# A graph kernel's sort loop: the weights' steps and the keys' transposes spread over turns, one copy moved from ScalarE to VectorE

### What is the reference?

```python
def reference(x, src, dst, ...):
    edge_index = jnp.stack([src, dst])          # 5000 edges, 10000 nodes
    x = _layernorm(x + _L0_gnn_ref(x, W, b, gamma, beta, edge_index), axis=-1)
    x = _layernorm(x + _L1_gnn_ref(x, src, dst, edge_attr_20, edge_weight, edge_attr_3, ...), axis=-1)
    return x

def _L0_gnn_ref(x, W, b, gamma, beta, edge_index):
    ...
    norm = dinv[src] * dinv[dst]
    for l in range(W.shape[0]):                 # 3 layers of 512x512
        h = x @ W[l].T
        agg = jax.ops.segment_sum(h[src] * norm[:, None], dst, num_segments=N) + b[l]
        ...                                     # batch norm
        x = jax.nn.relu(gamma[l] * xn + beta[l])
    return x
```

### What was edited?

The weight step is spread over three turns and done in every fourth one: TensorE in turn 4 + 4n, ScalarE one turn later, VectorE two turns later (`weight_step`). The transposes of one list are made in each odd turn, where both lists' were made in every fourth. The full-width copy `hot_loT` is made by VectorE (`keys`), with a semaphore of its own, `keys_out`, for which the next `turn` and the `look` wait; ScalarE keeps two copies. ScalarE's scaling of the second layer's weights by signs starts in turn 16.

```diff
--- before.py
+++ after.py
@@ -161,6 +161,7 @@
     raw_in, par_in, end_in, plain_in = (m.sem(f"ord_{n}") for n in ("raw_in", "par_in", "end_in", "plain_in"))
     w_in = [m.sem(f"ord_w_in{i}") for i in range(2)]
     hot = [m.sem(f"ord_hot{i}") for i in range(2)]
+    keys_out = m.sem("ord_keys_out")
     turned, turned_out, counted, pre_in, pre_ps = (m.sem(f"ord_{n}") for n in ("turned", "turned_out", "counted", "pre_in", "pre_ps"))
     root, inverses, vec, ranked_nodes = (m.sem(f"ord_{n}") for n in ("root", "inverses", "vec", "ranked_nodes"))
     new_ps, base, look_ps, looked, rank_ps, ranked = ([m.sem(f"ord_{n}{i}") for i in range(2)]
@@ -170,7 +171,11 @@
     cols, colsT, colsT_out, rows_out = (m.sem(f"ord_{n}") for n in ("cols", "colsT", "colsT_out", "rows_out"))
     signs, signed, wt, whi, wlo = (m.sem(f"ord_{n}") for n in ("signs", "signed", "wt", "whi", "wlo"))
     listed = [m.sem(f"ord_listed{i}") for i in range(4)]
-    CH, W_FROM = 10, 4
+    CH = 10
+
+    def weight_step(t, late):
+        n, off = divmod(t - 4 - late, 4)
+        return n if off == 0 and 0 <= n < 2 * C else None
 
     with nc.Block() as block:
         @block.sync
@@ -299,6 +304,10 @@
                 nc.vector.scalar_tensor_tensor(s.junk2[i][t % 2][:], s.ps_look[i][:, 0:NC], 1.0, s.hot_col[i][:, t, :],
                                                ALU.mult, ALU.mult, accum_out=s.pos[i][:, t:t + 1]).then_inc(looked[i], 1)
 
+            def keys(i, q):
+                dve.wait_ge(turned_out, 2 * q + i + 1)
+                nc.vector.tensor_copy(s.hot_loT[i][:, 4 * q * P:4 * (q + 1) * P], s.ps_t[:, 0:4 * P]).then_inc(keys_out, 1)
+
             for i in range(2):
                 nc.vector.memset(s.key[i][:], m.NPAD - 1).then_inc(filled, 1)
             nc.vector.memset(k.eps[:], LN_EPS)
@@ -314,6 +323,7 @@
             heads(1)
             nc.vector.tensor_copy(s.keyf[0][:], s.key[0][:])
             v.link(nc.vector.tensor_copy(s.keyf[1][:], s.key[1][:]))
+            keys(0, 0)
             dve.wait_ge(counted, 1)
             v.link(nc.vector.tensor_copy(s.cnt[0][:], s.ps_cnt[:, 0:NC]))
             nc.vector.tensor_reduce(s.rowsum[0][:, 0:1], s.cnt[0][:], axis=AX.X, op=ALU.add)
@@ -325,6 +335,7 @@
             starts(0)
             v.link(nc.vector.tensor_scalar(s.unt[:], s.unt[:], s.pre[0][:, 1:2], float(SKIP) - 1.0, ALU.add, ALU.add))
             nc.vector.tensor_copy(s.place_node[:], s.unt[:]).then_inc(ranked_nodes, 1)
+            keys(1, 0)
             dve.wait_ge(counted, 2)
             v.link(nc.vector.tensor_copy(s.cnt[1][:], s.ps_rank[0][:, 0:NC]))
             v.link(nc.vector.tensor_scalar(s.flag[:], s.cnt[1][:], 0.0, None, ALU.is_gt))
@@ -342,6 +353,8 @@
             for other in (s.base[0][1], s.base[1][0], s.base[1][1]):
                 nc.vector.tensor_copy(other[:, NC:2 * NC], s.base[0][0][:, NC:2 * NC]).then_inc(inverses, 1)
             starts(1)
+            for i in range(2):
+                keys(i, 1)
 
             dve.wait_ge(par_in, 48 * m.L)
             gamma = k.param[:, 1, :]
@@ -354,8 +367,10 @@
                         advance(i, t)
                     if t >= 1:
                         looks(i, t - 1)
-                if 0 <= t - W_FROM < 2 * C:
-                    n = t - W_FROM
+                if t % 2 == 1 and t // 4 + 2 < G4:
+                    keys(t % 4 // 2, t // 4 + 2)
+                n = weight_step(t, 2)
+                if n is not None:
                     dve.wait_ge(whi, n + 1)
                     nc.vector.tensor_tensor(k.wlo[n // C][:, n % C, :], s.ps_cnt[:], k.whi[n // C][:, n % C, :].bitcast(F32),
                                             ALU.subtract).then_inc(wlo, 1)
@@ -453,7 +468,7 @@
                 c.then_inc(counted, 1)
 
             def turn(i, q):
-                ge(pe, turned_out, 2 * q + i)
+                ge(pe, keys_out, 2 * q + i)
                 for x in range(4):
                     nc.tensor.transpose(s.ps_t[:, x * P:(x + 1) * P], s.hot_lo[i][:, 4 * q + x, :], k.identb[:])
                 for x in range(4):
@@ -479,6 +494,7 @@
                 nc.tensor.matmul(s.ps_rank[i][:, 0:P], k.identb[:], s.mask[:], start=False, stop=True).then_inc(rank_ps[i], 1)
 
             def look(i, t):
+                pe.wait_ge(keys_out, 2 * (t // 4) + i + 1)
                 pe.wait_ge(base[i], t + 1)
                 ge(pe, looked[i], t)
                 wide = s.base[i][0].shape[1]
@@ -504,11 +520,10 @@
                     look(i, t)
                     if t + 1 < ET - 1:
                         new(i, t + 1)
-                if t % 4 == 3 and t // 4 + 2 < G4:
-                    for i in range(2):
-                        turn(i, t // 4 + 2)
-                if 0 <= t - W_FROM < 2 * C:
-                    n = t - W_FROM
+                if t % 2 == 1 and t // 4 + 2 < G4:
+                    turn(t % 4 // 2, t // 4 + 2)
+                n = weight_step(t, 0)
+                if n is not None:
                     pe.wait_ge(signed, C * (n // C + 1))
                     ge(pe, wlo, n)
                     for c in range(C):
@@ -541,8 +556,7 @@
                 at = slice(4 * q * P, 4 * (q + 1) * P)
                 act.wait_ge(turned, 2 * q + i + 1)
                 nc.scalar.copy(s.lo_turned[i][:, at], s.ps_t[:, 0:4 * P])
-                nc.scalar.copy(s.col_turned[i][0:NC, at], s.ps_t[0:NC, 4 * P:8 * P])
-                nc.scalar.copy(s.hot_loT[i][:, at], s.ps_t[:, 0:4 * P]).then_inc(turned_out, 1)
+                nc.scalar.copy(s.col_turned[i][0:NC, at], s.ps_t[0:NC, 4 * P:8 * P]).then_inc(turned_out, 1)
 
             evict(0, 0)
             evict(1, 0)
@@ -556,17 +570,16 @@
                     ge(act, ranked[i], t - 1)
                     nc.scalar.activation(s.junk3[i][t % 2][:], s.ps_rank[i][:, 0:P], ACT.Relu, bias=s.minus1[:, 0:1],
                                          accum_out=s.rank[i][:, t:t + 1]).then_inc(ranked[i], 1)
-                if t % 4 == 3 and t // 4 + 2 < G4:
-                    for i in range(2):
-                        evict(i, t // 4 + 2)
-                if t < 2 * C:
-                    layer, c = divmod(t, C)
+                if t % 2 == 1 and t // 4 + 2 < G4:
+                    evict(t % 4 // 2, t // 4 + 2)
+                if t % 16 < C and t // 16 < 2:
+                    layer, c = divmod(t, 16)
                     act.wait_ge(signs, 1)
                     act.wait_ge(w_in[layer], 16)
                     nc.scalar.activation(s.rawW[layer][:, c, :], s.rawW[layer][:, c, :], ACT.Copy,
                                          scale=k.sgn[:, layer * C + c:layer * C + c + 1]).then_inc(signed, 1)
-                if 0 <= t - W_FROM < 2 * C:
-                    n = t - W_FROM
+                n = weight_step(t, 1)
+                if n is not None:
                     act.wait_ge(wt, n + 1)
                     nc.scalar.copy(k.whi[n // C][:, n % C, :], s.ps_cnt[:]).then_inc(whi, 1)
             for i in range(2):
```

### Where does the old version spend its time?

How to read it: one execution, slowest core, us unless ns; L and a number is a source line. 1 busy time by engine, 2 the same in 40 slices (tenths; PEclk the granted TensorE clock), 3 DMA queues, 4 the chain that set the end, 5 groups by cost and what they waited for, 6 DMA issues and landing times. The chain is left out here.

```text
span 1674.7 us, 24539 instructions
## 1 busy us (share of the span) xinstructions
PE 1324.3 (79%) x7509; PEld 1121.0 (67%) x7509; DVE 1115.0 (67%) x3189; ACT 905.2 (54%) x1789; POOL 902.2 (54%) x788
## 2 busy tenths in 40 slices
PE   4566499998999889999997999995454344999981
PEld 3455388887887768888876888884343334777760
DVE  7247566656556477776856778794877765677772
ACT  3464234444333657676755667652666563556663
POOL 5771467777776478878744432420333342256655
PEclk8788699999999999999998999996666667999995
DMA  2000598878778756777765556636888873256544
GB/s 64 2 2 3 175 311 265 273 241 272 251 243 273 242 193 240 249 247 256 252 210 185 199 183 211 223 112 212 326 320 334 322 302 73 64 101 138 126 102 105
DMA packets 133078, 330.64 MB, mean 197 GB/s; under 512 B 34420, under 2 KB 66828, under 8 KB 130132
## 3 DMA queue, kind: packets, MB, share of 16 engines
q1 hardware_dynamic: 80372, 185.94, 31.5%
q0 software_dynamic: 52576, 143.13, 28.5%
HBM read 166.39 MB, written 167.16 MB: 199 GB/s over the span
## 5 line engine op out<-in xcount | busy, mean ns | idle before, releaser
L1048 PE MATMUL ps_b<-yhi,whi 128*128 128x492 f32 (+1 forms) x960 | 397.5, 414 | 19.6 <-ACT aggT L940 15.0
L1048 PE MATMUL ps_b<-ylo,whi 128*128 128x492 f32 (+1 forms) x960 | 378.4, 394 | 0.0
L1048 PE MATMUL ps_b<-yhi,wlo 128*128 128x492 f32 (+1 forms) x960 | 378.1, 394 | 0.0
L940 ACT COPY aggT<-ps_b 128x492 f32<-128x492 f32 (+1 forms) x240 | 137.9, 575 | 310.0 <-PE ps_b L1048 309.8
L858 DVE BATCH_NORM_STATS2 stat<-aggT 128x6 f32<-128x492 f32 (+1 forms) x240 | 162.0, 677 | 149.5 <-ACT aggT L940 149.4
L700 POOL DMA_INDIRECT rows<-rows_out,node_at x160 | 185.8, 1161 | 106.7 <-ACT rows_out L946 59.3
L1048 PEld LDWEIGHTS ps_b<-yhi,whi 128*128 128x128 f32 x960 | 185.6, 193 | 50.9 <-ACT aggT L940 15.4
L1048 PEld LDWEIGHTS ps_b<-yhi,wlo 128*128 128x128 f32 x960 | 184.2, 192 | 38.4
L1048 PEld LDWEIGHTS ps_b<-ylo,whi 128*128 128x128 f32 x960 | 185.4, 193 | 30.2 <-issue 0.5
L1176 POOL DMA_INDIRECT out<-fin_out,node_at x80 | 79.4, 993 | 186.6 <-DVE fin_out L1245 98.3
L707 POOL TENSOR_TENSOR X<-X,own_row 128x1016 f32<-128x1016 f32 x40 | 96.5, 2415 | 131.4 <-ACT X L924 131.2
(11 more groups left out here) (407 smaller groups left out, 2944.3 us busy)
## 6 DMA issues: line engine op xcount, KB each, us to landing
z<-aggT SPq DMA_DIRECT2D x30, 1016.0 KB, 5.0
z<-aggT SPq DMA_DIRECT2D x30, 984.0 KB, 6.2
x_rows<-R SPq DMA_DIRECT2D x80, 256.0 KB, 4.1
fin_xr<-x_rows SPq DMA_DIRECT2D x20, 1024.0 KB, 9.0
X<-z SPq DMA_DIRECT2D x20, 1016.0 KB
X<-z SPq DMA_DIRECT2D x20, 984.0 KB
x<-fin_x SPq DMA_DIRECT2D x10, 1024.0 KB, 10.9
fin_X<-z SPq DMA_DIRECT2D x10, 1016.0 KB, 14.3
```

Of the source, the lines that this page charges most:

```text
L940: nc.scalar.copy(f.aggT[t % 2][:, j, 0:cols(t)], f.ps_b[j % 2][:, 0:cols(t)]).then_inc(x["copied"], 1)
L1048: o = nc.tensor.matmul(f.ps_b[j % 2][:, 0:n], w[:, c, j * P:(j + 1) * P], y[g % 2][:, c, 0:n], start=(c == 0 and i == 0), stop=(c == C - 1 ...
```

### How fast was the old version?

| | |
|---|---|
| time, median of 3 runs | 1674.76 us (1671.72 to 1677.17) |
| the profiled execution | 1676.42 us, span 1674.7 us, granted clock 0.888 |
| TensorE busy | 1324.3 us (79%) |
| VectorE busy | 1115.0 us (67%) |
| ScalarE busy | 905.2 us (54%) |
| GpSimd busy | 902.2 us (54%) |
| `advance` of the first list starts, turns 4 and 12 | at 40.06 and 88.67 us |
| TensorE's transposes waiting for ScalarE's full-width copy, 34 to 160 us | 13.1 us in 8 times |
| granted clock, 48 to 60 us and 101 to 139 us | 0.61 and 1.00 |

### What was predicted before the run?

The prediction took the sort loop to be bound by a ring between TensorE's look and VectorE's steps. Weights -23, keys +18, copies ahead of the loop +2.5 and clock +7 gave about +4 us: 1679 us, range 1668 to 1691.

### What happened to the run time?

Run time went up by 0.91%.

| | before | after |
|---|---|---|
| time, median of 10 runs each | 1676.31 us (1666.76 to 1684.07) | 1691.35 us (1684.42 to 1696.61) |
| ratio, with its 95% interval | | 1.0091 (1.0066 to 1.0116) |
| the profiled execution's span | 1674.7 us | 1694.5 us |
| first `advance` of turn 1 to that of turn 38 | 34.63 to 147.53 us: 112.9 us | 36.98 to 162.10 us: 125.1 us |
| granted clock printed for these turns | 0.84 | 0.82 (0.80 from 53 us on, see below) |

The changed kernel is slower by 0.91%, some 15 us. The stage behind the sort starts 14.4 us later: 2.35 us came ahead of turn 1 and 12.2 us between turns 1 and 38. So the whole loss lies in the part that was changed. (The two profiled spans differ by 5 us more than that, within the spread of single runs.)

The account below looks back on a forecast made before the run.

Parts of the forecast that it names:

- the mechanism: Sort loop: TensorE's look feeds VectorE's steps, whose end releases the next look; the wait the weights lose, the keys get.
- the clock's share: Sort loop: at the low clock level a stalled turn costs 1.4 us more; 7 us put on that.
- The weights' saving: Eight weight steps in the sort loop cost 26.8 us; with steps one turn apart, 4 kept, about 23 saved.
- the 0.5 us that was kept for each step: Weight steps: some 0.5 us each of TensorE's and VectorE's own work stays.
- The keys' wait: Loop's sixteen key-copy turns: 4.2 us each, an excess of 2.55; 40.8 against 22.8 us, so 18 lost.
- The key copies ahead of the loop: Four key copies ahead of the loop join VectorE's chain: about 2.5 us more.
- The sum: Whole change: -23 + 18 + 2.5 = -2.5 us at a good clock; with 7 for the low clock, about +4.
- The other side: Clock stays high through alternate turns, weights' stretch free of slow turns: about 1666 us; faster by over 0.3% given 0.22.

Follow-up runs that it names:

- run 12: Not a run's number: "in the run 12 of the 16" counts stalled turns in the changed kernel's profiled run; that kernel measured 1691.35 us.

### Why the prediction missed: the mechanism held, the clock's share was too small

The main cause of the loss is that VectorE's copy of the transposed keys stands in the same turn as the transposes and ScalarE's two copies that come before it. VectorE waited 50.8 us there in the loop's sixteen key copies (53.0 with one ahead of the loop), and TensorE's next look waited for VectorE. With the copy moved two turns later and every instruction kept, no key copy in the loop waited (2.2 us were left, ahead of it) and the kernel took 1646.93 us, against 1691.35 for the changed kernel (the kernel before took 1674.25 us beside the first and 1676.31 beside the second).

- **The weights' saving.** The prediction took off 23 us for weight steps whose three parts are a turn apart. The kernel before with that part of the change alone had a loop (turns 1 to 38) of 86.7 us in place of 112.9, 26.2 less, and took 1649.14 us. A turn with VectorE's subtraction took 1.70 us against 1.65 for a plain one, so the 0.5 us that was kept for each step was too much.
- **The keys' wait.** The prediction said that the wait that the weights lose goes to the keys, sixteen times, with stalled turns (those with a key copy) of 4.2 us at a good clock. The shortest measured 4.26. At full clock four turns are 2 x 4.26 + 1.70 + 1.64 = 11.9 us, against 9.5 with both lists transposed in every fourth turn: 2.4 more in each of 8 groups, 19 us; forecast 18. That the length is the chain of transposes, two ScalarE copies and one VectorE copy is shown by the run with VectorE's copy put first: a stalled turn was shorter by 1.1 us (4.26 to 3.16), which is what the two ScalarE copies take one behind the other.
- **The key copies ahead of the loop.** Forecast 2.5 us; turn 1 began 2.35 us later.
- **The clock, the step that failed.** The prediction allowed 7 us for TensorE's lower clock in the stalled turns. With the weights' part alone the 37 turns took 86.7 us at a mean clock of 0.98; in the changed kernel they took 125.1 us, at 0.80 from 53 us on (the profile's clock is not reliable ahead of 51 us). Of these 38.4 us 19 are the longer turns at full clock, so some 19 are left for the clock, nearly three times the 7. That is a remainder, but the turns themselves bear it out: the stalled turns' mean of 5.27 us over the 4.26 at full clock gives 16 us, and the turns between them, up to 2.13 us against 1.64 to 1.70, give near 5: 21 together, 2 more than the remainder. The term was 1.4 us a stalled turn at the low level, and 7 us of it stands for 5 turns of 16; the prediction gave no reason for so few. In the run 12 of the 16 were over 4.26 us, and at the low level one took 5.88, so 1.6 more. The low clock goes with the stalls and not with the spreading: with the copy two turns later and all else spread alike it was 0.91.
- **The sum.** -26.2 + 19 + 19 + 2.35 = +14 us, where the second 19 is that remainder, and the next stage began 14.4 us later; the forecast was -23 + 18 + 7 + 2.5, about +4. The measured median, 1691.35 us, lies just over the top of the range, 1691.
- **The other side.** A high clock through the alternate turns would have given 1666 us. No run of the changed kernel came near it; the lowest of ten was 1684.42.

That the price is the wait and not the copy itself is shown too: with its input ready, a copy of 0.69 us on VectorE lengthened two turns by 0.12 us together (3.42 against 3.30), where VectorE otherwise idles some 0.45 us in a plain turn. And the wait doesn't come of spreading: with transposes and weights spread and all three copies on ScalarE the kernel took 1652.58 us.

The three copies read one PSUM buffer of 2 KB in each partition, and they run one after the other in every version. The Trainium skill, "PSUM — Partial Sum Buffer", section "PSUM bank collisions raise a hardware error", says that two engines must not touch one bank in the same partitions at once, two readers included. No run here tried that, so this case doesn't show it; by that rule moving a copy to a second engine takes work off the first but can't shorten the chain while the buffer is one bank. In every version here semaphores keep the copies apart, so the traces show the chain and not what a collision would do: with VectorE's copy first, ScalarE waited for it instead (12.0 us in 9 times for each list).

### What carries over to other kernels?

An engine that a tight ring passes through must not be given a step whose input is made in the same turn: count the chain from the producer's last instruction of that turn, and put the consumer as many turns later as the chain is long. Here the same copy cost no more than 0.12 us two turns later and 2.6 us (4.26 against 1.65) in the same turn, before the clock; one turn later was not tried. A change made of two parts is best timed as two: here one part was worth 26 us of the loop and the other lost 38. Even with the copy two turns later the whole change took 1646.93 us, hardly under the 1649.14 of the weights' part alone, so nearly all of its worth lies in that part.

### What did the hardware show beside that?

Against the kernel with the weights' part of the change alone, TensorE's lower clock cost about as much as the longer turns themselves, some 19 us each (the clock's as a remainder). The pair of matmuls of one look took 0.64 us in a stretch granted 1.00 and 1.14 us in the changed kernel's slow stretches, as here, behind 2.28 us of idleness (timeline of the changed kernel, PE):

```profile
122.40 1.14 PE L501 MATMUL ord_ps_look<-ord_base,sel 128*128 128x240 f32 x2 [2.28 <-DVE ord_junkb L304]
```

The levels are 1.2 and 2.4 GHz, and a stretch's clock between 0.5 and 1.0 is a mixture of the two. In the changed kernel TensorE sat idle 2.2 to 2.6 us in every second turn, and the clock kept falling and rising (0.50 to 1.00 in the stalled turns). With the weights' part alone its transposes waited up to 1.8 us for ScalarE, but once in four turns, and the clock was 0.98; with stalled turns cut to 3.2 us it was 1.00 from 60 to 100 us. The Trainium skill, "TensorE: Matmul & The Clock Gate", Part 1, says that the gate sets the clock by how busy TensorE has been of late. These traces agree in direction (0.98 with the weights' part alone, 0.80 in the changed kernel from 53 us on); when in a turn the clock falls they don't settle. A stall on another engine can therefore cost twice: the wait, and slower matmuls behind it.
